# Own scores and the third logits bank interleaved head by head on TensorE

### What is the reference?

```python
qb = q.reshape(B, H, nb, bs, dk)                 # bs = WINDOW = 128, nb = 2, dk = 8
kw = jnp.concatenate([kp[:, :, :-1], kp[:, :, 1:]], axis=3)
scores = jnp.einsum('bhnrd,bhncd->bhnrc', qb, kw) * scale
valid = (dist >= 0) & (dist <= window) & (key_global >= 0)
scores = jnp.where(valid[None, None], scores, jnp.finfo(scores.dtype).min)
probs = jax.nn.softmax(scores, axis=-1)
out = jnp.einsum('bhnrc,bhncd->bhnrd', probs, vw)
```

### Which lines change?

The four heads of `s_own` for unit u+3 and the four of the third bank of `lg` for unit u are issued in turn, one head of each, followed by both masks. This block comes after `turn_out` and ahead of the first two banks of `lg`; before, `s_own` came ahead of `turn_out` and the third bank last. The waits for the shift rows and for the previous exponential now stand ahead of the block. The number of matmuls, their operands and shapes stay the same.

```diff
+            def logits_own(u, beside):
+                _, i, heads, _ = unit(u)
+                q, k = (t[0:DEEP, i, heads, :] for t in (qs, ks))
+                if beside < NU:
+                    pe.wait_ge(max_taken, 3 * beside - 1)
+                pe.wait_ge(shift_stacked[u % 4], 16 * (u // 4 + 1))
+                if u >= 1:
+                    pe.wait_ge(probs_made, u)
+                for n in range(UH):
+                    if beside < NU:
+                        scores_own_head(beside, n)
+                    in_columns(lg[:, 2, n * W:(n + 1) * W], k[:, n, W:T], q[:, n, W:T], n == 0,
+                               lambda g: g * Q4, lambda g: W)
+                if beside < NU:
+                    scores_own_mask()
+                own = lg[:, 2, :].rearrange("p (h q) -> p h q", h=UH)
+                mask(lambda g: own[g * Q4:(g + 1) * Q4, :, g * Q4:(g + 1) * Q4], tri[:, 0:1, :], UH)
...
             def logits(u):
...
-                pe.wait_ge(shift_stacked[u % 4], 16 * (u // 4 + 1))
-                if u >= 1:
-                    pe.wait_ge(probs_made, u)
                 for c in range(2):
...
-                    mask(lambda g: both[g * Q4:(g + 1) * Q4, :, :, g * Q4:(g + 1) * Q4], tri[:, :, :], 2)
-                for n in range(UH):
-                    in_columns(lg[:, 2, n * W:(n + 1) * W], k[:, n, W:T], q[:, n, W:T], n == 0,
-                               lambda g: g * Q4, lambda g: W)
-                own = lg[:, 2, :].rearrange("p (h q) -> p h q", h=UH)
-                mask(lambda g: own[g * Q4:(g + 1) * Q4, :, g * Q4:(g + 1) * Q4], tri[:, 0:1, :], UH).then_inc(logits_done, 1)
+                    mm = mask(lambda g: both[g * Q4:(g + 1) * Q4, :, :, g * Q4:(g + 1) * Q4], tri[:, :, :], 2)
+                mm.then_inc(logits_done, 1)
...
                     scores_both(ahead, 0)
-                    scores_own(ahead)
                 if 3 <= u < STEPS and u % DU == 1:
                     turn_out((u - 3) // DU)
                 if u < NU:
+                    logits_own(u, ahead)
                     logits(u)
```

More of the change, by code:

```diff
@@ L899, in scores_both, with scores_own_head, scores_own_mask @@
                 mask(lambda g: ends[g * Q4:(g + 1) * Q4, :, :, :], tri[:, :, :], 2).then_inc(scores_done, 1)
+            def scores_own_head(u, n):
+                q, k = score_operands(u)
+                in_columns(s_own[:, n * W:(n + 1) * W], q[:, n, 0:W], k[:, n, 0:W], n == 0,
+                           lambda g: 0, lambda g: (g + 1) * Q4)
+            def scores_own_mask():
+                own = s_own[:, :].rearrange("p (h k) -> p h k", h=UH)
+                mask(lambda g: own[g * Q4:(g + 1) * Q4, :, g * Q4:(g + 1) * Q4], tri[:, 1:2, :], UH).then_inc(scores_done, 1)
             def scores_own(u):
-                q, k = score_operands(u)
                 if u >= 1:
@@ L906, in scores_own @@
                 for n in range(UH):
[L907 to L910, removed]
+                    scores_own_head(u, n)
+                scores_own_mask()
[13 more added lines that the diff above has]
+                if beside < NU:
+                    scores_own_mask()
+                own = lg[:, 2, :].rearrange("p (h q) -> p h q", h=UH)
+                mask(lambda g: own[g * Q4:(g + 1) * Q4, :, g * Q4:(g + 1) * Q4], tri[:, 0:1, :], UH)
             def stacked(u):
```

### Where does the old version spend its time?

The page is one execution under the profiler, slowest core; times in us unless marked ns, Lnnn a source line. Parts: engine busy times, 40 slices in busy tenths (PEclk is TensorE's granted clock), DMA queues, the critical chain, the costliest instruction groups (busy, mean ns, idle before and its releaser), DMA issues. The chain is left out here.

```text
span 228.1 us, 8957 instructions
## 1 busy us (share of the span) xinstructions
PE 186.4 (82%) x3856; PEld 139.1 (61%) x3856; DVE 143.0 (63%) x352; ACT 81.1 (36%) x106; POOL 60.6 (27%) x118
## 2 busy tenths in 40 slices
PE   7997976757578968999899869979997977998720
PEld 3445655536466656888687648767875754887600
DVE  3476456564586687435763984198637449679864
ACT  2456215434353436234722620357236330101000
POOL 8000011020131131500620261026106106545322
PEclk9999999999999999999999988999999999999985
DMA  6745354753333463463442340000001000100101
GB/s 188 224 120 189 110 174 136 225 170 107 114 105 85 135 164 95 125 150 108 112 105 70 86 108 1 4 4 4 5 4 50 3 1 0 46 0 3 46 1 46
DMA packets 14969, 19.50 MB, mean 86 GB/s; under 512 B 1746, under 2 KB 13138, under 8 KB 13778
## 3 DMA queue, kind: packets, MB, share of 16 engines
q1 hardware_dynamic: 12978, 17.75, 26.5%
q10 hardware_dynamic: 1952, 1.18, 1.7%
HBM read 14.55 MB, written 4.19 MB: 82 GB/s over the span
## 5 line engine op out<-in xcount | busy, mean ns | idle before, releaser
L489 ACT ACTIVATE probs<-lg 128x1536 f32<-128x1536 f32 x32 | 46.4, 1451 | 75.9 <-PE lg L870 75.9
L584 DVE TENSOR_REDUCE negmax<-s_both 128x2 f32<-128x320 f32 x64 | 31.3, 489 | 48.2 <-PE s_both L870 45.4
L427 POOL CAST shift<-negmax 128x8 bf16<-128x8 f32 x32 | 13.7, 429 | 119.9 <-DVE negmax L584 119.9
L877 PE MATMUL lg<-qs,ks 74*32 74x160 bf16 (+4 forms) x1024 | 26.2, 216 | 3.9 <-issue 1.8
L894 PE MATMUL s_both<-ks,qs 72*32 72x160 bf16 x512 | 22.8, 237 | 7.2 <-DVE shift_rows L599 6.0
L877 PEld LDWEIGHTS lg<-qs,ks 74*32 74x32 bf16 x1024 | 20.3, 96 | 7.5 <-issue 5.0
L870 PE MATMUL lg<-tri,identb 128*32 128x128 bf16 x384 | 23.1, 220 | 1.9 <-issue 1.9
L1049 PE MATMUL cb<-ctx_sb,am 128*128 128x256 f32 x96 | 22.6, 386 | 1.6 <-DVE am L291 1.6
L963 PE MATMUL obank<-probs,v_aug 128*32 128x256 f32 x256 | 22.2, 392 | 2.0 <-issue 2.0
L1038 PE MATMUL cb<-xm,ctx_sb 128*128 128x256 f32 x96 | 23.1, 395 | 0.0
L584 DVE TENSOR_REDUCE negmax<-s_own 128x4 f32<-128x512 f32 x32 | 21.8, 680 | 0.1
(11 more groups left out here) (141 smaller groups left out, 328.7 us busy)
## 6 DMA issues: line engine op xcount, KB each, us to landing
qs<-spread SPq DMA_DIRECT2D x24, 192.0 KB
ks<-spread SPq DMA_DIRECT2D x24, 192.0 KB
spread<-parts SPq DMA_DIRECT2D x48, 64.0 KB, 2.5
ctx_sb<-ctxT SPq DMA_DIRECT2D x4, 256.0 KB, 3.5
x_sb<-x SPq DMA_DIRECT2D x4, 256.0 KB, 4.1
y_out<-res SPq DMA_DIRECT2D x3, 256.0 KB, 2.1
xT_sb<-xT SPq DMA_DIRECT2D x2, 256.0 KB, 3.6
xT_sb<-xT SPq DMA_DIRECT2D x1, 512.0 KB, 5.9
```

The source lines that it names most:

```text
L427: pool.tensor_copy(hi, nm).then_inc(high_made, 1)
L489: nc.scalar.activation(probs[:, u % 3, :], lg[:, :, :].rearrange("p a b -> p (a b)"), ACT.Exp, scale=SCALE).then_inc(probs_made, 1)
L584: dve.tensor_reduce(dst, scores, AX.X, ALU.max, negate=True).then_inc(max_taken, 1)
L877: pe.matmul(place[g * Q4:(g + 1) * Q4, cols], stationary[:, g * Q4:(g + 1) * Q4], moving[:, cols], start=first, stop=False, skip_group_che ...
```

### How fast was the old version?

| | |
|---|---|
| time, median of 3 runs | 229.87 us (227.22 to 233.18) |
| profiled execution: its time, its span | 229.87 us, 228.1 us |
| busy over the span: PE, PEld, DVE, ACT, POOL | 186.4, 139.1, 143.0, 81.1, 60.6 us |
| PE busy from 60 to 80, 80 to 100, 100 to 120, 140 to 160 us | 15.59, 16.82, 19.23, 18.45 us |
| idle time of PE from 60 to 160 us that ended with "shift_rows L599" of DVE | 3.4 us in 7 waits |
| the same, "issue" before `s_own`, `s_both` L926, `lg` | 2.3, 2.3, 3.7 us |
| mean granted clock of TensorE | 0.976 |

### What happened to the run time?

New time over old: 1.0148, so slower.

| | before | changed |
|---|---|---|
| median of 12 executions | 229.08 us | 233.16 us |
| ratio, 95% interval | | 1.0148 (1.0093 to 1.0204) |
| profiled execution: its time, its span | 229.87 us, 228.1 us | 235.57 us, 233.7 us |
| mean granted clock of the profiled execution | 0.976 | 0.933 |

A forecast was written before the change was run, and what follows sets the result against it. It took TensorE to set the end of most steps, VectorE or idle time labelled issue the rest. Savings of 3.3 us less 1.3 us lost, some falling elsewhere, made about 2 us: 227.7 us, range 224.0 to 231.0.

The forecast's parts named there:

- what stands against the gain: Three or four steps where turn_out waits for o_sb end 0.18 us later instead of 0.20 us earlier: 1.3 us lost.
- the loss by later maxima of the own scores: On VectorE, the own-block maxima were to come no later in the other odd steps, so no loss there.
- The sum: Over the loop, 15 x 0.20 + 14 x 0.02 = 3.3 us saved, 1.3 us lost, about 2 us net.
- the saving in all 29 steps: In the logits and own scores: 0.20 us in each of 15 steps with turn_out, 0.02 in each of 14 without.
- its premise, TensorE busy nearly throughout: From 60 us on PE is busy most of every step, 19.23 of 20 us from 100 to 120 us.
- its own prices: Saving per step: 0.20 us with turn_out (1.02 to 0.82 us), 0.02 us without it.
- The strongest way to lose: Own scores' maxima come late, VectorE's loop stretches about 0.2 us in 29 steps: 235.5 us; chance of slower 0.07.
- the three waits: Ahead of the own scores: the shift rows, the previous exponential and turn_out, making their maxima late.

### Why was the prediction wrong?

In this part a "step" is one turn of the loop over u. The "own scores" are `s_own`, the "shift rows" the two rows of maxima that a DMA adds to `qs`, and the "block" is the own scores and the third bank of `lg` made in turn, at the new place: behind `turn_out` and behind the waits for the shift rows and for the previous exponential.

**What was forecast and what came.** The prediction was 227.7 us, 224.0 to 231.0, a gain of about 2 us. Measured were 233.16 us against 229.08, a ratio of 1.0148 (1.0093 to 1.0204): a loss.

**The main cause: the new place of the own scores in steps 0 to 15.** With the block only in steps 0 to 15 the ratio was 1.014 (1.007 to 1.021), with the block only from step 16 on 0.991 (0.985 to 0.996), and with the own scores at their new place in steps 0 to 15 but not interleaved 1.016 (1.005 to 1.027). With the own scores at their old place and only the third bank moved ahead it was 1.000 (0.990 to 1.010). So the loss needs neither the interleaving nor the new order of the banks. The new place without interleaving in all steps gave 1.006 (0.990 to 1.020) over four executions, which settles nothing. In the traces steps 0 to 15 took 59.4 to 61.6 us in the four that had the old place there and 63.3 to 66.0 us in the six that had the new place in most or all of them, the kernel with added matmuls apart.

**What the new place does there.** In the first steps TensorE waits for the DMA of the shift rows, and the own scores used to be made ahead of such a wait. Step 2 of the kernel before, then of the changed kernel (PE is TensorE, DVE VectorE; the rightmost figures are the idle time before the instruction and what ended it):

```profile
38.39 0.32 PE L894 MATMUL s_both<-ks,qs 72*32 72x160 bf16 x8 [0.24 <-DVE shift_rows L599]
...
38.58 0.30 PE L877 MATMUL s_own<-ks,qs 72*32 72x32 bf16 x12
...
40.59 0.32 PE L877 MATMUL lg<-qs,ks 74*32 74x160 bf16 x8 [1.54 <-DMA qs<-shift_rows]
```

```profile
41.56 0.42 PE L894 MATMUL s_both<-ks,qs 72*32 72x160 bf16 x7
...
44.31 0.24 PE L877 MATMUL s_own<-ks,qs 72*32 72x32 bf16 x4 [2.21 <-issue]
...
44.93 0.69 DVE L584 TENSOR_REDUCE negmax<-s_own 128x4 f32<-128x512 f32 x1 [2.27 <-PE s_own L870]
```

Before, the own scores are made ahead of the wait of 1.54 us; now they come behind the idle time, and VectorE waits 2.27 us for them. The label issue says only that no recorded event ended the 2.21 us; that they are again a wait for the DMA is argued from the kernel before, not shown.

**The step that failed** is the count of what stands against the gain. The prediction put the loss by later maxima of the own scores at nothing ("no later, so no loss"), and named the waits that now stand ahead of them, for the shift rows and for the previous exponential, only as a rival. VectorE, which between 34 and 95 us had not waited for the own scores in any of the four traces with the old place, waited for them 5.2 us in the changed kernel, and 2.7 to 7.5 us in the six traces with the new place. In step 0 their maximum started 2.00 us behind the start of scores_both instead of 0.84, although the DMA landed as early as before. Some of this is an exchange and no loss: the waits for the transposed output fell from 3.3 to 0.8 us, and 1.4 of the 5.2 us follow idle time labelled issue in step 7, which in the kernel before made VectorE wait 2.6 us for the transposed output instead. The trace of the kernel before had the sign of the loss in the wait of 1.54 us shown above, right behind finished own scores.

**The sum had two more faults.** It took the saving in all 29 steps that make own scores, although its premise, TensorE busy nearly throughout, was read from 60 us on, when step 7 is running. And it counted 15 steps with `turn_out` and 14 without; the loop has 13 and 16, which at its own prices makes 2.9 us and not 3.3.

**The strongest way to lose, as the prediction put it,** was close in its mechanism and wrong in its place. It had the own scores stand behind the three waits and VectorE's loop stretch by 0.2 us in all 29 steps, 235.5 us in all. The loss is of that kind, but lies in the first 16 steps, and from step 16 on there is none. In the traces it is 4 us, or 3.3 us (60.7 to 64.0) without three that come from executions longer than the median of their kernels; a ratio of 1.014 is 3.2 us. It was the main outcome, and the prediction gave slower by over 2% only 0.07 and no price to a smaller loss of this kind.

**The clock was lower too, on two chips of three.** On one chip the mean granted clock was 0.941 over six executions of the changed kernel and 0.958 over seventeen of before; with the block in steps 0 to 15 it was 0.948, with the block only from step 16 on 0.958. On a second one it was 0.943 with the new place, not interleaved, in steps 0 to 15 against 0.957. But on the third the kernel with the block in all steps but the first four was slower by 1.7 per cent at a mean clock of 0.943, and that of the kernel before beside it was 0.943 as well; so the clock is not all of the loss. The stretches between 32 and 98 us show where, first the kernel with the block only from step 16 on, then the changed kernel, then the one that has the new place without interleaving in steps 0 to 15 (columns: us, busy time of PE, PEld, DVE, ACT, POOL with counts, granted clock, DMA share, GB/s):

```profile
32.00:50.00 18.00, 11.34 (x499) 8.89 (x498) 10.43 (x27) 6.52 (x7) 2.32 (x10) 1.00 0.58 170
50.00:66.00 16.00, 12.32 (x457) 9.66 (x461) 10.36 (x26) 7.70 (x9) 2.85 (x8) 1.00 0.37 105
66.00:82.00 16.00, 12.59 (x432) 9.70 (x428) 11.53 (x30) 7.74 (x8) 4.22 (x9) 1.00 0.41 123
82.00:98.00 16.00, 13.96 (x434) 11.24 (x436) 9.28 (x24) 5.91 (x7) 4.47 (x11) 1.00 0.56 160
```

```profile
32.00:50.00 18.00, 13.15 (x420) 11.16 (x422) 9.12 (x22) 5.68 (x7) 1.58 (x8) 0.72 0.53 158
50.00:66.00 16.00, 10.87 (x395) 7.83 (x391) 9.33 (x25) 6.89 (x8) 2.62 (x8) 0.99 0.37 102
66.00:82.00 16.00, 14.80 (x498) 11.87 (x490) 10.99 (x26) 7.24 (x8) 3.64 (x8) 0.90 0.40 115
82.00:98.00 16.00, 12.28 (x359) 9.07 (x353) 11.37 (x30) 6.70 (x7) 4.25 (x10) 0.79 0.47 134
```

```profile
32.00:50.00 18.00, 13.22 (x485) 10.19 (x487) 10.69 (x27) 6.91 (x9) 2.31 (x10) 0.91 0.56 171
50.00:66.00 16.00, 12.00 (x383) 9.11 (x373) 8.65 (x22) 6.33 (x8) 1.87 (x6) 0.88 0.39 109
66.00:82.00 16.00, 14.72 (x444) 11.63 (x440) 10.02 (x24) 6.68 (x8) 3.64 (x8) 0.80 0.31 93
82.00:98.00 16.00, 12.47 (x365) 9.41 (x356) 11.27 (x30) 6.98 (x7) 3.65 (x10) 0.79 0.47 133
```

In the first 18 us PE is busy 1.8 us longer in the changed kernel (13.15 against 11.34) for fewer matmuls (420 against 499): that is work at half clock, not more work. The first fall, from 2.4 to 1.2 GHz at 34.9 us, comes as PE sets in again behind gaps of 0.87 us (for VectorE) and 0.74 us (for the DMA) with only one group of scores between them. In a second trace of the changed kernel these gaps were 0.87 and 1.23 us, and the fall came 0.9 us behind the second. With matmuls without use put into those gaps the clock was 1.00 from 32 to 66 us. The Trainium skill, page "TensorE: Matmul & The Clock Gate", section "HAM oscillation — how this bites in real kernels", tells of a matmul kernel whose waits for a DMA, about 3 to 5 us each, bring the clock down, so that the work behind each wait starts slow. The trace agrees in that a fall stands behind a wait for a DMA and slows the work there, but its waits are shorter, 0.87 and 0.74 us.

**What stays open** is how the loss divides, and how it comes about between steps 4 and 15. At full clock the later place accounts for about 0.2 us in step 0. An estimate from single traces, by how long steps 0 to 15 ran at half clock: with 10 us of it they took 61.2 us at the old place and 63.3 us at the new one, so the place costs about 2 us at an equal clock; and at the new place they took 65.1 us and more with 20 us of it, 2 us more again. But a fall does not cost the same everywhere: at the old place it was 59.4 to 61.6 us with none, and the kernel with added matmuls had its clock back in the first steps and was 2.7 per cent slower than before, at least in part through its added work. Why most traces with the new place have more time at half clock behind step 4 as well, no run shows. Nor does one separate the three things that the own scores now stand behind; `turn_out`, which first runs in step 3, has no part in the first three steps.

**The gain was there, smaller than forecast, where TensorE is the limit.** In a step with turn_out the prediction expected the block and the other two banks to take 0.82 us instead of 1.02, 0.20 us saved. They took 0.83 us (0.43 and 0.40). But from scores_both to the next scores_both it is 1.60 us before (103.65 to 105.25) and 1.51 us now (109.27 to 110.78), 0.09 us saved. The rest is a term that the sum did not have: the transposes start 0.31 us behind scores_both, where the own scores started 0.21 us behind it, so 0.10 us of the saving is lost. From one exponential to the next, steps 17, 21 and 25, which have turn_out, were 0.12 to 0.18 us shorter. Without turn_out the own scores and the three banks stayed at 0.84 us together, as forecast. Step 19, whose turn_out waits for o_sb, got longer by 0.17 us (3.22 against 3.05), forecast were 0.18 us, and so did step 27.

Altogether this is little. Over the steps 17 to 22 and 25 to 27 the five traces with the old order there took 46.6 to 47.1 us and the six with the new one 46.0 to 46.4 us, about 0.5 us less. The two steps between them, 23 and 24, took 9.2 to 13.3 us with either order, by idle time labelled issue and falls of the clock. So the ratio of 0.991 for the block from step 16 on, 2 us, is more than the steps account for, and the medians of all executions, 227.31 against 227.19 us, show no gain. What the runs show is that the block costs nothing there.

### What carries over to other kernels?

Before work is moved, list all waits it will stand behind, not only the one next to it: small independent work ahead of a wait is a filler, and balancing it into the block behind the wait makes a gap of it. Judge such a change stage by stage; here the same block gained a little where the engine was busy nearly without a gap and lost where it waited for others, and turning it on by step number took the loss away. One trace on each side does not show a difference in clock: the same kernel ranged from 0.925 to 0.958 on one chip.

### What did the runs show of the hardware that was not expected?

- Column tiles with unequal work already balance themselves across banks. In a step without turn_out, own scores (longest in the last column tile), two equal banks and the third bank (longest in the first) took 0.84 us, and the evenly loaded order takes the same 0.84 us; in the timeline matmuls of the next bank start in the free tiles while the slow tile still works on the last.
- The clock fell behind gaps well under a microsecond each, 0.87 and 0.74 us with a little work between them, while in the kernel before gaps of 1.99 and 2.35 us (at 50.8 and 61.6 us) left it at 1.00. The length of one gap doesn't foretell a fall here.
- Idle time labelled issue stands at the same places of the program with different lengths from run to run: in step 23 ahead of the masks of a bank of `lg` it was 0.20 to 2.17 us. In the trace of the kernel before, seven of the eight such gaps between 45 and 74 us stand 246 to 255 of TensorE's matmuls and weight loads apart. Such idle time moves single profiles by up to 2 us, more than half of what this change does.
